# Tokenizer loop of a one-core vision-tower kernel: matmul operands traded, two tokens per output tile, and phases formed in PSUM

### What is the reference?

```python
dt = jnp.exp(log_dt)
dtA = A * dt[:, None]
Ct = B[None] * C / (1.0 - dtA / 2) * dt[:, None]
dA = (1.0 + dtA / 2) / (1.0 - dtA / 2)
dA_log = jnp.log(dA)
l = jnp.arange(L, dtype=jnp.float32)                 # L = 512
V = jnp.exp(dA_log[:, :, None] * l)
K = 2.0 * jnp.einsum('chn,hnl->chl', Ct, V).real     # 16 channels, 256 tokens, 64 states
...
h = h + attention(layernorm(h))
h = h + feed_forward(layernorm(h))
```

### Which lines change?

The two products that make L are no longer added: every token takes two matmuls that accumulate in PSUM. R, 64 columns wide, becomes the stationary operand and L the moving one, so that a token's result is 64 rows by 128 columns; two tokens are written to the two halves of one PSUM tile. That result lies the other way round, so ScalarE copies it out (`mid`), TensorE transposes it back, eight transposes a chunk, and ScalarE copies it out once more. The turn rate of every state is cut into three bf16 parts, sent through DRAM, and laid out as a 65-row stationary operand (`lead`); two bf16 matmuls per chunk form the phases in PSUM for 16 tokens. ScalarE adds the rounding constant and takes it off again into bf16; two matmuls with a negated identity take the whole turns off in PSUM; ScalarE takes the sine from there.

```diff
-    CS = 13
+    PAIRS = CH // 2
+    PARTS = 3
+    ROWS = 65
...
-        ph, nf = (xin[:, k].rearrange("p c n -> p (c n)").rearrange("p (u t a) -> p u t a", u=2, t=CH)
-                  for k in range(2))
+        lead = [cst64[:].rearrange("p q t -> p (q t)").bitcast(BF16).rearrange("p (c e n) -> p c e n", e=2, n=NST),
+                bri[:].rearrange("p a n r -> p (a n r)").bitcast(BF16).rearrange("p (c e n) -> p c e n", e=2, n=NST)]
+        HEAD = 3 * NCH // 4
+        chunks = [slice(0, HEAD), slice(HEAD, NCH)]
+        col = nat[:, 16:20].rearrange("p k a n -> p (k a n)").bitcast(BF16).rearrange("p (t a) -> p t a", t=CH)
+        neg = iar[:].rearrange("p a n -> p (a n)").bitcast(BF16)[:, 0:P]
+        sn = xin[:, 0].rearrange("p c n -> p (c n)").rearrange("p (u t a) -> p u t a", u=2, t=CH)
+        nf = xin[:, 1, 0:8].rearrange("p c n -> p (c n)")
+        nb = xin[:, 1, 8:12].rearrange("p c n -> p (c n)").bitcast(BF16)
+        spread = aim[:, 0, 0:CH]
+        part = [nat[:, 20 + i].rearrange("p a n -> p (a n)")[:, 0:NST].bitcast(BF16).rearrange(
+            "p (a n) -> p a n", a=2) for i in range(PARTS)]
+        mid = nat[:, 0:16].rearrange("p k a n -> p (k a n)").rearrange("p (u j q) -> p u j q", u=2, j=PAIRS)
...
+            sp.wait_ge(s_parts, PARTS)
+            for i in range(PARTS):
+                sp.dma_start(turn_d[i].rearrange("(a p) n -> p a n", p=P), part[i]).then_inc(s_turnw, 16)
+            sp.wait_ge(s_turnw, 16 * PARTS)
+            sp.wait_ge(s_lead, 6)
+            for i in range(PARTS):
+                for g, some in zip(lead, chunks):
+                    for e in range(2):
+                        sp.dma_start(g[CH * i:CH * i + CH, :, e],
+                                     turn_d[i].rearrange("(c t) n -> t c n", t=CH)[:, some]).then_inc(s_turn, 16)
...
-            def phases(ch):
-
-                if ch >= 2:
-                    act.wait_ge(nf_ready, ch - 1)
-                for t in range(CH):
-                    ins = act.activation(ph[:, ch % 2, t], c("iota_a"), ACT.Identity,
-                                         scale=par[:, 1, ch * CH + t:ch * CH + t + 1], bias=c("off_r"))
-                ins.then_inc(ph_ready, 1)
-
             def rounded(ch):
 
                 act.wait_ge(ph_ready, ch + 1)
+                act.activation(nf, ps67, ACT.Identity, bias=big[:, 0:1]).then_inc(rr_ready, 1)
+                act.wait_ge(rr_ready, ch + 1)
+                act.activation(nb, nf, ACT.Identity, bias=big[:, 1:2]).then_inc(n_ready, 1)
+
+            def sines(ch):
+
+                act.wait_ge(fr_ready, ch + 1)
                 if ch >= 2:
                     act.wait_ge(r_ready, ch - 1)
-                act.activation(nf[:, ch % 2], ph[:, ch % 2], ACT.Identity, bias=big[:]).then_inc(rr_ready, 1)
+                act.activation(sn[:, ch % 2].rearrange("p t a -> p (t a)"), ps67, ACT.Sin, scale=TWO_PI
+                               ).then_inc(sin_ready, 1)
+
+            def turned(ch):
+
+                for k in range(2):
+                    act.wait_ge(half_ready, 2 * ch + k + 1)
+                    if ch >= 2:
+                        act.wait_ge(tr_ready, ch - 1)
+                    act.activation(mid[:, ch % 2, 4 * k:4 * k + 4], ps[ch % 2 * 2 + k].rearrange(
+                        "p (j q) -> p j q", j=4), ACT.Copy).then_inc(mid_ready, 1)
 
             def tokens(ch):
 
-                act.wait_ge(mm_ready, ch + 1)
+                act.wait_ge(tr_ready, ch + 1)
                 if ch >= 2:
                     act.wait_ge(out_done[ch % 2], 16 * (ch // 2))
                 for k in range(2):
-                    ins = act.activation(hs[:, ch % 2, 8 * k:8 * k + 8], ps[ch % 2 * 2 + k][:].rearrange(
+                    ins = act.activation(hs[:, ch % 2, 8 * k:8 * k + 8], ps[4 + k].rearrange(
                         "p (t a) -> p t a", t=8), ACT.Copy)
                 ins.then_inc(hs_ready, 1)
 
             act.wait_ge(s_xd, 4)
-            act.wait_ge(s_par, 2)
-            phases(0)
             rounded(0)
+            sines(0)
+            rounded(1)
             for ch in range(NCH):
-                act.wait_ge(nf_ready, ch + 1)
-                act.activation(nf[:, ch % 2], nf[:, ch % 2], ACT.Sin, scale=-TWO_PI
-                               ).then_inc(sin_ready, 1)
                 if ch + 1 < NCH:
-                    phases(ch + 1)
-                    rounded(ch + 1)
+                    sines(ch + 1)
+                turned(ch)
+                if ch + 2 < NCH:
+                    rounded(ch + 2)
                 if ch:
                     tokens(ch - 1)
             tokens(NCH - 1)
...
+            pool.wait_ge(s_parts, PARTS)
+            pool.memset(col[64:65], 1.0).then_inc(s_col, 1)
+            pool.wait_ge(s_wph, 2)
+            for g in lead:
+                pool.memset(g[0:64], 0.0).then_inc(s_lead, 1)
+                pool.memset(g[64:65, :, 0], 0.25).then_inc(s_lead, 1)
+                pool.memset(g[64:65, :, 1], 0.0).then_inc(s_lead, 1)
...
+            rest = nat[:, 23]
+            dve.tensor_copy(part[0], u).then_inc(s_parts, 1)
+            dve.wait_ge(s_parts, 1)
+            st(dve.tensor_tensor(rest, u, part[0], ALU.subtract))
+            dve.tensor_copy(part[1], rest).then_inc(s_parts, 1)
+            dve.wait_ge(s_parts, 2)
+            st(dve.tensor_tensor(rest, rest, part[1], ALU.subtract))
+            dve.tensor_copy(part[2], rest).then_inc(s_parts, 1)
+            st(dve.tensor_tensor(spread[0:64], c("ident")[0:64, 0:CH], c("ident")[0:64, CH:2 * CH], ALU.add))
+            st(dve.tensor_tensor(spread[0:64], spread[0:64], c("ident")[0:64, 2 * CH:3 * CH], ALU.add))
+            dve.tensor_tensor(col[0:64], spread[0:64, :, None].to_broadcast([64, CH, 64]),
+                              c("iota_a")[0:64, None, :].to_broadcast([64, CH, 64]), ALU.mult).then_inc(s_col, 1)
+            dve.tensor_scalar(neg, c("ident"), -1.0, None, ALU.mult).then_inc(s_col, 1)
...
-            def fractions(ch):
-
-                dve.wait_ge(rr_ready, ch + 1)
-                dve.scalar_tensor_tensor(nf[:, ch % 2], nf[:, ch % 2], ROUND, ph[:, ch % 2], ALU.subtract, ALU.subtract
-                                         ).then_inc(nf_ready, 1)
-
-            fractions(0)
             for ch in range(NCH):
                 t0, u = ch * CH, ch % 2
                 if ch >= 2:
-                    dve.wait_ge(mm_ready, ch - 1)
+                    dve.wait_ge(half_ready, 2 * ch - 2)
                 for k in range(2):
-                    ins = dve.tensor_tensor(L[:, u, k].rearrange("p t (c b) -> p t c b", b=8),
-                                            X[:, k, t0:t0 + CH, :, None].to_broadcast([P, CH, BATCH, 8]),
-                                            Pb[:, k, t0:t0 + CH, None, :].to_broadcast([P, CH, BATCH, 8]), ALU.mult)
-                    st.mark(ins)
-                st.wait(st.n)
-                dve.tensor_tensor(L[:, u, 0, 0:CS], L[:, u, 0, 0:CS], L[:, u, 1, 0:CS], ALU.add).then_inc(l_ready, 1)
+                    dve.tensor_tensor(L[:, u, k].rearrange("p t (c b) -> p t c b", b=8),
+                                      X[:, k, t0:t0 + CH, :, None].to_broadcast([P, CH, BATCH, 8]),
+                                      Pb[:, k, t0:t0 + CH, None, :].to_broadcast([P, CH, BATCH, 8]), ALU.mult
+                                      ).then_inc(l_ready, 1)
                 dve.wait_ge(sin_ready, ch + 1)
                 dve.wait_ge(s_er, ch // 2 + 1)
-                dve.tensor_tensor(R[:, u], nf[:, u], ER[:, t0:t0 + CH], ALU.mult).then_inc(r_ready, 1)
-                if ch + 1 < NCH:
-                    fractions(ch + 1)
...
+            def turns_of(ch):
+
+                if ch:
+                    pe.wait_ge(sin_ready, ch)
+                for k in range(2):
+                    g = lead[ch // HEAD][0:ROWS, ch % HEAD]
+                    ins = pe.matmul(ps[6 + k], g.rearrange("p e n -> p (e n)"),
+                                    col[0:ROWS, 8 * k:8 * k + 8].rearrange("p t a -> p (t a)"), start=True, stop=True)
+                ins.then_inc(ph_ready, 1)
+
+            def whole_off(ch):
+
+                pe.wait_ge(n_ready, ch + 1)
+                for k in range(2):
+                    ins = pe.matmul(ps[6 + k], neg, nb[:, 512 * k:512 * k + 512], start=False, stop=True,
+                                    skip_group_check=True)
+                ins.then_inc(fr_ready, 1)
+
+            def products(ch, b):
+
+                u = ch % 2
+                for j in range(4 * b, 4 * b + 4):
+                    for k in range(2):
+                        for half in range(2):
+                            t = 2 * j + half
+                            ins = pe.matmul(ps[u * 2 + b][64 * half:64 * half + 64, (j % 4) * P:(j % 4) * P + P],
+                                            R[:, u, t], L[:, u, k, t], start=k == 0, stop=k == 1)
+                ins.then_inc(half_ready, 1)
+
+            def back(ch):
+
```

(91 more changed lines are left out.)

### What did one profiled run look like?

One profiled execution on the slowest core, in us unless ns is written; L12 is line 12 of the kernel. 1 busy time (PEld: TensorE's weight loads), 2 busy tenths in 40 slices (PEclk: granted clock), 3 DMA queues, 4 the chain that ended last, 5 costly groups with the idle time before them and its releaser, 6 DMA issues. The chain is left out here.

```text
span 1650.1 us, 31523 instructions
## 1 busy us (share of the span) xinstructions
PE 1468.4 (89%) x11656; PEld 988.8 (60%) x11710; DVE 1273.1 (77%) x2389; ACT 1001.9 (61%) x2539; POOL 580.4 (35%) x600
## 2 busy tenths in 40 slices
PE   2099967999999999999978887869999799999997
PEld 2099955667776677776655766657666344444443
DVE  8999936777777777777753347349999799999996
ACT  7799916888778887788862224168887333333332
POOL 0000003544545554445440000016777633333333
PEclk9555558999999999999998699979999999999999
DMA  2022252333333232333345026166886344444443
GB/s 84 1 51 64 54 159 76 103 107 95 95 117 120 96 95 95 106 115 101 102 152 189 1 89 231 51 208 194 222 221 162 84 103 100 102 102 103 101 98 89
DMA packets 233098, 183.09 MB, mean 111 GB/s; under 512 B 163568, under 2 KB 164976, under 8 KB 232944
## 3 DMA queue, kind: packets, MB, share of 16 engines
q1 hardware_dynamic: 232944, 181.07, 38.8%
HBM read 93.98 MB, written 59.77 MB: 93 GB/s over the span
## 5 line engine op out<-in xcount | busy, mean ns | idle before, releaser
L1063 PE MATMUL al_ps<-w,al_xT 128*128 128x512 f32 (+2 forms) x1024 | 352.0, 498 | 0.0
L1063 PEld LDWEIGHTS al_ps<-w,al_xT 128*128 128x128 f32 x1024 | 192.7, 193 | 127.4 <-issue 107.3
L2221 POOL TENSOR_TENSOR ff_zq<-ff_z,ff_back 128x1024 bf16<-128x1024 fp8e4 x64 | 122.5, 1914 | 210.9 <-DVE ff_z L2245 210.9
L451 PE MATMUL tk_ps<-tk_w,tk_l 128*128 128x64 f32 x512 | 119.6, 422 | 57.7 <-DVE tk_w L420 50.9
L2187 ACT ACTIVATE ff_sg<-af_ps 128x1024 f32<-128x1024 f32 x64 | 65.5, 1024 | 148.7 <-PE af_ps L2270 148.7
L451 PEld LDWEIGHTS tk_ps<-tk_w,tk_l 128*128 128x128 f32 x512 | 114.2, 332 | 60.3 <-issue 60.3
L756 POOL TENSOR_TENSOR al_qv<-al_qv,al_qe 128x512 f32<-128x512 f32 x48 | 63.1, 1315 | 220.5 <-PE al_ps L1126 220.5
L2270 PE MATMUL af_ps<-wuT,xqT 128*128 128x512 bf16 x502 | 121.4, 382 | 7.5 <-DVE ff_z L2237 4.9
L2291 PE MATMUL af_ps<-wdT,ff_zT 128*128 128x512 bf16 x504 | 121.6, 382 | 6.1 <-DMA ff_zT<-ff_zq 5.7
L2270 PE MATMUL af_ps<-wgT,xqT 128*128 128x512 bf16 x500 | 120.5, 381 | 2.6 <-ACT ff_sg L2187 1.8
L2041 PE MATMUL af_ps<-ag_w,ag_aT 128*128 128x512 f32 x256 | 112.6, 593 | 1.7 <-ACT af_ps L1877 1.7
(11 more groups left out here) (299 smaller groups left out, 3387.6 us busy)
## 6 DMA issues: line engine op xcount, KB each, us to landing
al_hx<-h_s SPq DMA_DIRECT2D x36, 256.0 KB, 2.7
o_s<-al_o SPq DMA_DIRECT2D x32, 272.0 KB, 2.2
h_s<-tk_w SPq DMA_DIRECT2D x16, 512.0 KB, 3.8
v_s<-al_v SPq DMA_DIRECT2D x32, 256.0 KB, 2.3
k_s<-al_kT SPq DMA_DIRECT2D x32, 256.0 KB, 2.3
q_s<-al_qT SPq DMA_DIRECT2D x32, 256.0 KB, 2.7
lt_k<-k_s SPq DMA_DIRECT2D x16, 512.0 KB, 4.9
lt_v<-v_s SPq DMA_DIRECT2D x16, 512.0 KB, 3.7
```

The lines of the kernel that those rows point to most:

```text
L451: ins = pe.matmul(o, L[:, u, 0, t], R[:, u, t], start=True, stop=t < CS)
L1063: ins = pe.matmul(out, xT[:, T, k], w[:, k, cols], start=False, stop=True, skip_group_check=True)
L2221: pool.tensor_tensor(zq[:, u].rearrange("p (k s) -> p k s", s=QB), z8[:, u].rearrange("p (k s) -> p k s", s=QB), back[:, u, :, None].to_br ...
```

### What were the times without the change?

| | before |
|---|---|
| median of three runs | 1651.97 us (1649.67 to 1652.32) |
| the profiled execution | 1651.92 us |
| its span | 1650.1 us |
| first L product of the loop starts on VectorE | 72.64 us |
| first matmul of the loop | 80.33 us |
| last copy out of PSUM of the loop | ends at about 222.2 us (221.13 plus 1.08) |
| TensorE busy over the span | 1468.4 us (89%) |
| VectorE busy over the span | 1273.1 us (77%) |
| ScalarE busy over the span | 1001.9 us (61%) |

### What was expected?

The prediction took VectorE as tightest before, at 8.90 us a chunk; 16 x (8.90 - 5.95) = 47 us saved, less about 4 us for the clock and 2 us for setup and way out, left 41: 1611 us, between 1602 and 1630.

### What happened to the run time?

The edit saved 2.9% of the run time.

| | before | after |
|---|---|---|
| median | 1652.14 us (1649.67 to 1652.63, 4 runs) | 1603.55 us (1602.40 to 1607.26, 4 runs) |
| ratio to before | | 0.9707, 95% interval 0.9686 to 0.9728 |
| the profiled execution, its span | 1651.92, 1650.1 us | 1607.26, 1605.5 us |
| start of the first and of the last R product | 78.97, 211.43 us | 77.37, 164.13 us |
| one chunk, first to last R product / 15 | 8.83 us | 5.78 us, in the steady part 5.75 |

An R product is the VectorE pass that multiplies the sine by the decay, one in each chunk. The loop ends 48.1 us earlier; the medians differ by 48.6 us. The profiled execution after is the longest of its four: it is 44.7 us shorter than the profiled one before, so 3.5 us of what the loop gained went again behind the tokenizer, and that is not read here.

What follows compares the result with a forecast made beforehand.

Steps and rivals of the forecast that it cites:

- three engines were near full: Tokenizer loop before: of 40 us VectorE is busy 39.16, ScalarE 38.24 and TensorE 37.55.
- VectorE was the tightest: Tokenizer loop before: two L products, addition, whole turns and R sum to 8.90 us a chunk on VectorE, 142 us over 16.
- VectorE and ScalarE would be equally tight in the new loop: New loop: VectorE keeps 5.79 us a chunk, ScalarE five passes of at most 1.15 us, about 5.7 us.
- a pace of 5.95 us: New loop: each chunk falls from 8.90 to 5.95 us, saving 47 us over 16 chunks.
- tiles in different column halves overlap: TensorE's products: a pair takes no more than 0.15 us, at most 4.8 us for 32 pairs at full clock.
- the clock would rise: TensorE in the new loop: clock rises from 0.50 within the first chunks; about 4 us lost before it does.
- setup and the longer way out: Setup on VectorE and the way out through the turn back: about 2 us lost.
- The way to the other side: TensorE's clock stays at 0.50, needing about 10.4 us a chunk; time about 1680 us; slower was given 0.15.

### Why was the prediction right, and which terms were mis-sized?

**The main cause.** The tokenizer loop went from 8.83 to 5.75 us a chunk, 16 x 3.08 = 49 us against 48.6 us measured, because all three of its engines were relieved at once. Neither half of the change gained anything alone; in the better of two orders tried for each, the kernel took about 1% longer than before. With the operands traded alone it took 1670.1 us (ratio 1.011), with ScalarE busy 110.9 of 120 us of the loop, mostly with the sixteen phase instructions; with the phases on TensorE alone it took 1666.6 us (1.009), with TensorE busy 120 of 120 us at clock 0.50. Both together took 1603.6 us. The phases on TensorE free ScalarE and take the whole turns off VectorE; the traded operands let TensorE do the addition, and do it at full clock on two column halves at a time.

**That three engines were near full, and that the change had to relieve each.** Right. The two halves run alone show it for ScalarE and TensorE. For VectorE it rests on the length of its queue before, 8.6 to 8.7 us a chunk; no run left VectorE as it was and relieved the other two.

**That VectorE was the tightest, at 8.90 us a chunk.** Not quite. The trace of before has a closed round of 8.83 us: whole turns, sine, sixteen phases, rounding, whole turns again, each starting as the last one ends. VectorE's own queue was 0.1 to 0.2 us shorter than that round, since one pass starts about 0.1 us before the last one's recorded end. The sum came out nearly the same; the reading was of busy shares where the order of starts was needed.

**That VectorE and ScalarE would be equally tight in the new loop, at a pace of 5.95 us.** This step failed in the engine, though little in the size. The prediction summed 5.79 us for VectorE and about 5.7 for ScalarE, put TensorE at 5 to 6, and took 5.95 without saying how. The pace was 5.75, and TensorE set it: it had no idle time in 60 us, and one more VectorE pass, which holds VectorE for 1.14 us a chunk, made the chunk only 0.92 us longer, so VectorE alone would run at 5.53. In the second chunk, where TensorE has no transposes yet and VectorE no gap, the R products are 5.55 us apart. That the forecast pace came so near is partly luck, as the two engines lie 0.2 us apart. The pace before was 8.83 instead of 8.90, so the term was 16 x (3.08 - 2.95) = 2.1 us too small.

**That tiles in different column halves overlap, at no more than 0.15 us a pair.** Right. A pair took 0.119 us (32 records, 16 pairs, from the first weight load at 126.04 us to the next job's at 127.94). With all matmuls of one column half issued ahead of those of the other, the same 32 records took 3.33 us instead of 1.97, and the kernel 1647.8 us: 44 of the 48.6 us hang on the order of three loops.

**That the clock would rise, at a cost of about 4 us.** The rise was right, the cost too high. The granted clock was 0.52 in the first 3.6 us of the loop's products and 1.00 in the next 3.7 and in the steady loop. The first 32 records took 3.62 us instead of 1.97. The first chunk took 6.61 us instead of 5.75, and the next two, partly without transposes, 5.55 and 5.64; over the three together only about 0.6 us shows. Why the clock rose is not shown: the prediction gave the columns that stream behind each weight load as the reason, and the runs agree with that but do not isolate it.

**That setup and the longer way out would cost about 2 us.** They cost about 0.6, as what is left over: the loop ends 48.1 us earlier, where 16 chunks less the cold start give 49.3 - 0.6 = 48.7. VectorE's new setup made the first L product 0.3 us later (72.96 us instead of 72.64). The turn back and the second copy did not lengthen the end: from the start of the last R to the last copy out takes 9.9 us instead of 10.8, because the products are faster.

So the forecast of 1611 us was 7.5 us above the 1603.6 measured, with every mis-sized term on the careful side: pace 2.1 us, clock 3.4, setup and end 1.4, and the rest lies between the loop and the medians. No two of these errors cancelled, and the result lies 1.6 us above the lower end of the range. The way to the other side, a clock that stays at 0.50, did not come about here, but it did with the phases alone, where TensorE needed 9.60 us a chunk.

### What carries over to other kernels?

When several engines are nearly full, find the round that closes without a gap in the timeline before naming one of them as the limit, and be ready for each half of a change to be worth nothing, or less, on its own, as here. When a narrow operand moves behind wide weight loads, trade the two and put two results side by side in the column halves; then issue the matmuls so that neighbours use different halves, since the order alone was worth 44 us here. When a term has been moved to an engine, look who waits next: here two engines ended within 0.2 us of each other, and by this trace a further cut on VectorE alone should bring nothing, which no run tested.

### What did the runs show of the hardware that had not been expected?

TensorE's records can fill a stretch without the clock rising. With 64 columns moving behind each 128-column f32 weight load the records covered 120 of 120 us, 512-column bf16 matmuls among them, and the granted clock was 0.50, the 1.2 GHz level, throughout; this was the run with the phases alone. With 128 columns moving behind 64-column loads it rose to 1.00, the 2.4 GHz level, within the first chunk, and with the operands traded alone, TensorE idle for 39% of the time, it still stood at 0.83 on average. The alternation of the column halves is not the cause, as the clock was 1.00 from 100 to 160 us with one half after the other too. The runs do not part the width of the load from that of the moving operand. The Trainium skill, TensorE: Matmul & The Clock Gate, Part 1: The HAM clock gate, has the clock set by how busy the array has been. If records without a gap had brought the higher level, the run with the phases alone would have fallen, by an estimate, to VectorE's pace, 7.47 us between its first two R products, and to 16 x (8.83 - 7.47) = 22 us below before, about 1630 us; it took 1666.6, so here the measurement decides. The Trainium skill, Trainium Kernel Development and Optimization, section Performance Expectations, warns that matmul busy time is a bad measure of how close a kernel comes to TensorE's limit, because matmuls are pipelined; the trace agrees, with records that covered all of the time at either level of the clock.

Passes on VectorE that follow each other without a wait start about 0.1 us before the recorded end of the one ahead (1.23 us recorded, 1.13 to 1.14 from start to start), so sums of recorded durations overstate a full queue: 8.90 for what took less than 8.83.
